# Output projections taken batch by batch with the stages behind them, and row maxima turned ahead of planned searches

**Profile.** How to read it: one execution, slowest core, us unless ns; L and a number is a source line. 1 busy time by engine, 2 the same in 40 slices (tenths; PEclk the granted TensorE clock), 3 DMA queues, 4 the chain that set the end, 5 groups by cost and what they waited for, 6 DMA issues and landing times. The chain is left out here.

```text
span 2378.8 us, 32621 instructions
## 1 busy us (share of the span) xinstructions
PE 1856.6 (78%) x10773; PEld 811.3 (34%) x10773; DVE 1635.0 (69%) x2675; ACT 1313.5 (55%) x2675; POOL 434.8 (18%) x559
## 2 busy tenths in 40 slices
PE   1673749999999999668475577773689999999974
PEld 0452302222222222136354452321234444444423
DVE  5885658999999999231797249994366666666613
ACT  1452517888888888624442524551346656566532
POOL 1002520000000000050000239992000000000002
PEclk9776959999999999969677568885889999999977
DMA  1000320101010100110000104444424333343121
GB/s 48 1 1 25 66 68 20 30 20 31 19 32 19 33 19 19 27 34 0 1 0 1 33 20 156 153 156 129 127 68 122 109 116 97 114 119 110 55 48 36
DMA packets 80716, 135.85 MB, mean 57 GB/s; under 512 B 16313, under 2 KB 65359, under 8 KB 72865
## 3 DMA queue, kind: packets, MB, share of 16 engines
q1 hardware_dynamic: 77900, 132.82, 19.4%
q10 hardware_dynamic: 2656, 1.05, 0.2%
HBM read 88.44 MB, written 45.38 MB: 56 GB/s over the span
## 5 line engine op out<-in xcount | busy, mean ns | idle before, releaser
L1336 ACT ACTIVATE p_probs<-banks 128x512 f32<-128x512 f32 (+3 forms) x1792 | 875.3, 554 | 321.2 <-PE banks L1241 309.7
L1241 PE MATMUL banks<-p_q,p_k 51*128 51x512 bf16 (+8 forms) x2560 | 709.6, 353 | 34.2 <-issue 18.9
L1296 DVE TENSOR_REDUCE p_rowmax<-banks 128x1 f32<-128x1024 f32 x512 | 602.3, 1220 | 55.6 <-PE banks L1217 41.9
L1217 PE MATMUL banks<-p_k,p_q 48*128 48x512 bf16 (+4 forms) x1792 | 527.4, 370 | 80.1 <-DMA p_k<-first_k_parts 30.7
L1300 DVE CUSTOM_DVE_ANT_0 p_masked_scores<-banks,p_unmasked 128x896 f32<-128x896 f32 (+7 forms) x512 | 381.1, 757 | 259.2 <-issue 205.5
L1259 PE MATMUL banks<-p_probs,p_v 128*32 128x512 f32 (+3 forms) x3584 | 433.1, 560 | 6.2 <-ACT p_outs L1309 5.4
L1241 PEld LDWEIGHTS banks<-p_q,p_k 51*128 51x128 bf16 (+2 forms) x2560 | 231.8, 97 | 524.2 <-ACT p_probs L1336 332.6
L1217 PEld LDWEIGHTS banks<-p_k,p_q 48*128 48x128 bf16 (+1 forms) x1792 | 130.1, 97 | 235.4 <-DVE p_rowmax L1296 70.8
L709 DVE TENSOR_TENSOR p_parts<-p_rest,p_parts 128x512 bf16<-128x512 f32 x96 | 134.5, 1401 | 21.6 <-ACT p_parts L729 19.3
L257 POOL TENSOR_TENSOR rstd<-var_eps,minus_half 128x8 f32<-128x8 f32 x28 | 45.9, 1639 | 539.5 <-DVE var_eps L235 539.5
L738 POOL TENSOR_TENSOR p_whole<-p_rot 128x512 f32<-128x512 f32 x80 | 128.2, 1603 | 68.3 <-DVE p_rot L703 38.4
(11 more groups left out here) (192 smaller groups left out, 2018.7 us busy)
## 6 DMA issues: line engine op xcount, KB each, us to landing
p_q<-second_q_parts SPq DMA_DIRECT2D x96, 320.0 KB
p_k<-second_k_parts SPq DMA_DIRECT2D x96, 320.0 KB
second_k_parts<-p_parts SPq DMA_DIRECT2D x32, 384.0 KB, 2.5
second_q_parts<-p_parts SPq DMA_DIRECT2D x32, 384.0 KB, 2.5
attention_out<-p_outs SPq DMA_DIRECT2D x256, 18.0 KB
p_k<-first_k_parts SPq DMA_DIRECT2D x64, 64.0 KB
p_o_t<-attention_out SPq DMA_DIRECT2D x32, 128.0 KB
first_k_parts<-p_parts SPq DMA_DIRECT2D x32, 96.0 KB, 1.9
```

The costliest lines, as they stand in the source:

```text
L1217: last = nc.tensor.matmul(big[:, find_bank(i, n) + half, 0:w], operand(qe, s, 0, j, r, q0, q0 + P), operand(ke, s, 0, j, r, c0, c0 + w), s ...
L1241: last = nc.tensor.matmul(big[:, score_bank(slot), c0 - half * BANK:BANK], operand(ke, s, c, j, r, kt * P, (kt + 1) * P), operand(qe, s, c ...
L1296: nc.vector.tensor_reduce(rowmax[:, x, at:at + 1], src[:, 0:w], AX.X, ALU.max, negate=True).then_inc(found, FOUND)
L1336: nc.scalar.activation(probs[:, n % PROBS, heads[u % HG], c0:BANK], big[:, score_bank(slot), c0:BANK], ACT.Exp, scale=scale).then_inc(exp_ ...
```

**Old kernel.**

| What | Value |
|---|---|
| busy share of the span: TensorE, VectorE, ScalarE, GpSimd | 78%, 69%, 55%, 18% |
| granted TensorE clock over the span | 0.874 |
| mean granted clock, 1011 to 1070 us and 2319 to 2379 us | 0.66 and 0.70 |
| two reciprocals 64x512 (project_out) | 6.55 us |
| one spreading matmul record 64x512, two for each product | 0.85 us apart |
| normal or addition, 128x1024, VectorE | 1.22 us |
| statistics of a batch: 8 bn_stats, 8 bn_aggr, one sum | 1.64 + 0.64 + 0.17 us |
| power of a batch, GpSimd | 1.64 us |
| `first_ffn`: 16 tiles normalised, ScalarE | 6.26 us |
| addition over 128x4096, GpSimd | 8.8 us |
| table load of the exponential, first in each attention | 1.28 us |

**Task.**

```python
x = x + 0.5 * L0_ffn(layernorm(x))    # FP4 quantised, 128 -> 352 -> 128
x = x + L0_attn(layernorm(x))         # below
x = x + 0.5 * L0_ffn(layernorm(x))
x = x + 0.5 * L1_ffn(layernorm(x))    # one linear layer: W plus a low-rank part, and a bias
x = x + L1_attn(layernorm(x))         # causal, 16 heads of 8 + 32, no bias
x = x + 0.5 * L1_ffn(layernorm(x))
return x

def L0_attn(x):                       # 16 heads of 8
    n = layer_norm(x, g1, beta1)
    q, k, v = rope(n @ Wq + bq), rope(n @ Wk + bk), n @ Wv + bv
    x = x + softmax(q @ k.T / sqrt(8)) @ v @ Wo + bo
    return x + relu(layer_norm(x, g2, beta2) @ W1 + b1) @ W2 + b2
```

**Change tried.**

- In TensorE's order of an attention, a turn is put where the planner had it among the finds of its gap; before, it came behind all of them. A small exponential runs at the start of each attention's ScalarE program.
- `project_out` and `first_ffn` become one stage, `first_out_and_ffn`; statistics run per batch, the feed-forward per 512 rows, and the stage also takes the statistics of `xs` that the FP4 stage behind it needs. `project_out`, `lora_linear` and `store` at the end become `second_out_and_lora`.
- The sums are kept as 64 partitions of 4 x 256 numbers, a quarter of a head's row on each partition, and inverted per batch.
- The biases bo and b2 are added by GpSimd in `first_prepare`.
- Both new stages are unrolled, where the old ones looped over two batches at a time.

In the diff, bodies that do what the old ones did, tiles and semaphores are left out.

```diff
+        class Statistics:
+            def __init__(self, name, src):
+                self.src = src
...
+            def moments(self, dve, b):
+                c = slice(b * TB, (b + 1) * TB)
+                for k in range(b * TB, (b + 1) * TB):
+                    nc.vector.bn_stats(stats[:, k, :], self.src[:, k, :]).then_inc(self.taken, 1)
+                dve.wait_ge(self.taken, (b + 1) * TB)
+                for k in range(b * TB, (b + 1) * TB):
+                    nc.vector.bn_aggr(moments[:, k, :], stats[:, k, :]).then_inc(self.gathered, 1)
+                dve.wait_ge(self.gathered, (b + 1) * TB)
+                nc.vector.tensor_scalar(var_eps[:, c], moments[:, c, 1], LN_EPS, None,
+                                        ALU.add).then_inc(self.variance_ready, 1)
+            def power(self, pool, b):
+                c = slice(b * TB, (b + 1) * TB)
+                pool.wait_ge(self.variance_ready, b + 1)
+                nc.gpsimd.tensor_tensor(rstd[:, c], var_eps[:, c], minus_half[:, c], ALU.pow).then_inc(self.rstd_ready, 1)
+            def offset(self, dve, b):
+                c = slice(b * TB, (b + 1) * TB)
+                dve.wait_ge(self.rstd_ready, b + 1)
+                nc.vector.scalar_tensor_tensor(shift[:, c], moments[:, c, 0], -1.0, rstd[:, c],
+                                               ALU.mult, ALU.mult).then_inc(self.shift_ready, 1)
...
-        def fp4_ffn():
+        def fp4_ffn(rows_known):
...
-            layer_stats(xs, LN_EPS)
+            if not rows_known:
+                layer_stats(xs, LN_EPS)
...
         def first_prepare(ys):
...
 
+                    @block.gpsimd
+                    def _(pool):
+                        for b in range(B):
+                            rows = slice(b * TB, (b + 1) * TB)
+                            pool.wait_ge(residual_done, (b + 1) * TB)
+                            nc.gpsimd.tensor_tensor(ys[:, rows, :], ys[:, rows, :], bo[:].unsqueeze(1).to_broadcast(
+                                [P, TB, D]), ALU.add).then_inc(biases_added, 1)
+                            nc.gpsimd.tensor_tensor(xs[:, rows, :], xs[:, rows, :], b2[:].unsqueeze(1).to_broadcast(
+                                [P, TB, D]), ALU.add).then_inc(biases_added, 1)
...
         def attention(a):
...
                         arrived[k] = act + 5500
+                        turn_at.append(f)
                         k += 1
...
-                            while f < late[u]:
-                                find(f)
-                                f += 1
-                            while k < turned[u]:
-                                turn_rowmax(k)
-                                k += 1
+                            while f < late[u] or k < turned[u]:
+                                if k < turned[u] and f >= turn_at[k]:
+                                    turn_rowmax(k)
+                                    k += 1
+                                else:
+                                    find(f)
+                                    f += 1
...
+                        act.wait_ge(started, 1)
+                        nc.scalar.activation(outs[0:1, 0, 0:1], ident[0:1, 0:1], ACT.Exp).then_inc(warmed, 1)
+                        act.wait_ge(warmed, 1)
...
-        def project_out(dst, wo_in, bo_in):
...
-        def first_ffn(ys):
...
+        class Projection:
+            def __init__(self, name, lb, dst, wo_in):
+                self.dst, self.wo_in = dst, wo_in
...
+            def load_weights(self, e):
+                e.dma_start(self.head_rows[:], t["head_rows"]).then_inc(self.weights_in, 16)
+                e.dma_start(self.wo[:], self.wo_in).then_inc(self.weights_in, 16)
+            def load_sums(self, e, b):
+                for g in range(NG):
+                    e.dma_start(self.sums[16 * g:16 * g + 16, b, :], out_dram_g[b * NG + g, V9 - 1].rearrange(
+                        "j (q n) -> (j q) n", q=4)).then_inc(self.sums_in[b], 16)
+            def load_rows(self, e, b):
+                for g in range(NG):
+                    e.dma_start(self.rows[32 * g:32 * g + 32, b, :], out_dram_g[b * NG + g, 0:8].rearrange(
+                        "d j s -> (d j) s")).then_inc(self.rows_in[b], 16)
+            def invert(self, dve, b):
+                dve.wait_ge(self.sums_in[b], NG * 16)
+                nc.vector.reciprocal(self.inverse[:, b, :], self.sums[:, b, :]).then_inc(self.inverted, 1)
+            def spread(self, pe, b):
+                if b == 0:
+                    pe.wait_ge(self.weights_in, 2 * 16)
+                pe.wait_ge(self.inverted, b + 1)
+                wait(pe, self.normalized, b)
+                for q in range(4):
+                    last = nc.tensor.matmul(big[:, q // 2, (q % 2) * QUARTER:(q % 2 + 1) * QUARTER], self.head_rows[:, q, :],
+                                            self.inverse[:, b, :], start=True, stop=True)
+                last.then_inc(self.spread_ready, 1)
+            def normalize(self, dve, b):
+                dve.wait_ge(self.spread_ready, b + 1)
+                dve.wait_ge(self.rows_in[b], NG * 16)
+                wait(dve, self.projected, b - 1)
+                nc.vector.tensor_tensor(self.normal[:, b % 2, :], self.rows[:, b, :], banks(0, 2),
+                                        ALU.mult).then_inc(self.normalized, 1)
+            def project(self, pe, b):
+                pe.wait_ge(self.normalized, b + 1)
+                wait(pe, self.added, b)
+                for k in range(TB):
+                    last = nc.tensor.matmul(big[:, 2 + k // 4, (k % 4) * D:(k % 4 + 1) * D],
+                                            self.normal[:, b % 2, k * P:(k + 1) * P], self.wo[:], start=True, stop=True)
+                last.then_inc(self.projected, 1)
+            def add(self, dve, b):
+                dve.wait_ge(self.projected, b + 1)
+                x8 = self.dst[:, b * TB:(b + 1) * TB, :]
+                nc.vector.tensor_tensor(x8, x8, big[:, 2:4, :].rearrange("p a (t d) -> p (a t) d", d=D),
+                                        ALU.add).then_inc(self.added, 1)
+                dve.wait_ge(self.added, b + 1)
+        def first_out_and_ffn(ys):
+            ph = phase()
+            NK = FF // P
+            CHUNKS = 2 * B
+            TURN, UP, DOWN = 4, 5, 7
+            with ExitStack() as local:
+                def lb(name, shape, dt=F32):
+                    return local.enter_context(nc.sbuf_tensor(ph + name, shape, dt))
...
+                out = Projection(ph, lb, ys, t["a1_wo"])
+                mid = Statistics(ph + "mid", ys)
+                end = Statistics(ph + "end", xs)
+                with nc.Block() as block:
+                    @block.sync
+                    def _(sp):
+                        out.load_weights(sp)
+                        out.load_rows(sp, 0)
+                        sp.dma_start(w1[:], t["a1_w1"]).then_inc(ffn_weights_in, 16)
+                        sp.dma_start(cols[:], t["a1_cols2"]).then_inc(ffn_weights_in, 16)
+                        sp.dma_start(w2[:], t["a1_w2"].rearrange("(k p) d -> p k d", p=P)).then_inc(ffn_weights_in, 16)
+                        for b in range(1, B):
+                            out.load_rows(sp, b)
+                    @block.scalar
+                    def _(act):
+                        def normalize(c):
...
+                        def copy(c):
...
+                        def relu(c):
...
+                        for b in range(B):
+                            out.load_sums(act, b)
+                        act.wait_ge(ffn_weights_in, 3 * 16)
+                        normalize(0)
+                        normalize(1)
+                        copy(0)
+                        for c in range(CHUNKS):
+                            if c + 1 < CHUNKS:
+                                copy(c + 1)
+                            relu(c)
+                            if c + 2 < CHUNKS:
+                                normalize(c + 2)
+                    @block.tensor
+                    def _(pe):
+                        def turn(c):
...
+                        def up(c):
...
+                        def down(c):
...
+                        for b in range(2):
+                            out.spread(pe, b)
+                            out.project(pe, b)
+                        pe.wait_ge(ffn_weights_in, 3 * 16)
+                        turn(0)
+                        for c in range(CHUNKS):
+                            if c + 1 < CHUNKS:
+                                turn(c + 1)
+                            up(c)
+                            if c:
+                                down(c - 1)
+                            if c < 2:
+                                out.spread(pe, c + 2)
+                                out.project(pe, c + 2)
+                        down(CHUNKS - 1)
+                    @block.vector
+                    def _(dve):
+                        def add(c):
...
```

(193 more changed lines are left out.)

142 lines of the change are left out of this document (54 added, 88 removed).

**Estimate beforehand.** The prediction took hand-overs between stages and engines, not one engine's work, to bound the kernel where the change acts. Its terms, -7.5 - 23 - 21 + 1 = -50.5 us, gave 2334 us, range 2320 to 2350.

**Outcome.** New time over old: 0.9757, so faster.

The changed kernel takes 2327.07 us (median of four runs, 2322.52 to 2328.98) against 2384.67 us before: the ratio is 0.9757, with a 95% interval of 0.9740 to 0.9774, or 57.6 us less. The profiled execution took 2326.98 us, its span is 2325.2 us. The forecast was 2334 us, between 2320 and 2350.

What follows compares the result with a forecast made beforehand.

Steps and rivals of the forecast that it cites:

- Row maxima: Both attentions: an earlier first turn hides its round trip behind searches, so each starts sooner, -3.5 and -4 us.
- 7.5 in all: Both attentions: TensorE work fills the rest, so the earlier starts shift the ends by 7.5 us together.
- First projection to the second FP4 stage: First fused stage: statistics overlap, two stage starts go, FP4 begins without statistics; 135.4 to 112 us, -23 us.
- a clean overlap: First fused stage: the better case, in which the overlap is clean, -30 us instead of -23.
- Second projection to the end: Second fused stage, 74.9 us before: four batches in a chain, three of four stores go early, -21 us.
- some 56 us: Second fused stage: length of the chain of four batches, each waiting on VectorE, ScalarE and TensorE in turn.
- First preparation: First preparation stage: GpSimd's eight additions of about 2.2 us end close to the block's end, +1 us.
- The way to slower: Both fused stages: batches wait for the previous power, TensorE's clock stays low; each grows 30 us, 2437 us; slower 0.02.

**Why the prediction was right, and which terms were not.**

The kernel takes 2327.07 us instead of 2384.67, and the forecast was 2334 us. The direction and the size came out, but two large terms were wrong in opposite directions, so that the total came out this close is in part luck. **The main cause of the 57.6 us is three savings: statistics and projections hidden in the first fused stage, the projection joined with the feed-forward (27.5 us between the profiles), row maxima turned ahead of searches (20.4 us by putting them back), and the second fused stage, the projection joined with the last linear layer and the store (11.8 us).** The second is shown by undoing it. Of the first, the statistics at its end are (9.0 us of the kernel's time by taking them out again); the rest of it and the third are durations of stages in two profiles, and no run undid the joining of the stages alone. In both joined stages the first normalised rows reach TensorE some 30 us sooner (25.1 us after the first load instead of 54.9, and 24.6 instead of 55.8).

- **Row maxima: right in mechanism, too small by two thirds.** A turn is the step on TensorE that makes a row of the maxima of a half (512 queries); finds are the searches for these maxima. The forecast took 3.5 and 4 us, the time that TensorE stood idle ahead of the first score of each attention. That was right for the starts: from the first find to the first score of the first attention 28.65 us instead of 32.56, and from the first load to the first score of the second 31.41 instead of 35.45. What failed is the step from there to "7.5 in all", which took the rest of both attentions as full of TensorE work. It holds for the first attention, where putting back all turns but the first cost nothing (682.40 against 682.22 us). In the second, half 3 had the same wait as the start: a turn that was ready stood behind six groups of finds, the copy of its row came 6.08 us after the maxima were split into parts, and TensorE stood idle for 4.12 us ahead of the half's first score; with the turn earlier that idle time is gone and half 3 is worth 4.9 us. It is not the longest delay that counts: in half 2 the copy came 7.80 us after the split and now comes after 2.42, and its first score gained nothing beyond what the start had. Some 5.4 us more came in steps of at most 1.3 us from half 4 on. With the first turn alone ahead of the finds the second attention took 668.04 us, with all of them 657.72, with none 673.42; the kernel took 2339.42, 2327.07 and 2347.44 us.
- **First projection to the second FP4 stage: right, forecast -23 us, measured -27.5.** The forecast gave -30 for a clean overlap. The chunks, 512 rows of the feed-forward each, ran at 7.69 us (1053.43 to 1061.12), close to the forecast's 8; the last two projections inside the feed-forward ended 51.4 us after the first load (1053.16), forecast 49; and the last statistics and hand-over took 5.4 us, not 7 (1104.27 to 1109.67). Taking only the statistics of the FP4 stage out of the fused stage again made the kernel 2336.06 us.
- **Second projection to the end: the right sign, half the size, forecast -21 us, measured -11.8.** The step that failed is "some 56 us" for a chain of four batches: the last store is issued 68.4 us after the first load (2252.60 to 2321.02). Before it was 77.3 us (2294.39 to 2371.71); the 74.9 us that the forecast took off from run to the first of the four stores. The first batch came 31.2 us sooner to its transposition, but from there to the last addition it is 43.8 us instead of 18.3, batch behind batch. One part of that is known. The forecast had no term for VectorE's shift (the step that makes -mean x power), which took 0.19 us for all four batches at once before. For one batch, 128x8 elements, it took 2.3 us whenever GpSimd's addition of 128x1024 started just ahead of it, and it stood on the chain three times. With these additions held back until the shift was made, the stage took 65.93 us instead of 72.60, and the kernel 2320.95 us. The rest of the miss, some 2.5 us (72.60 - 65.93 is 6.7 of the 9.2), was not parted. TensorE's clock is a candidate that no run tested: the granted clock was 0.56 from 2252 to 2290 us, where projecting a batch took 3.8 us; in the first fused stage, at 1038 and 1051 us, at a clock of 0.95 over 1030 to 1053 us, it took 2.05 us. The forecast's chain had no term for that.
- **First preparation: forecast +1 us, measured +3.5.** This stage now has GpSimd add two biases. The forecast looked at when these eight additions end; it did not see that VectorE's copies of 128x1024 stand still beside them (0.69 us alone, 1.74 to 2.65 us here). Without the additions the stage was back at 107.07 us. The kernel was not measurably shorter for it (2326.22 us), so this term cannot be carried to the total.
- **The way to slower did not come.** It let every batch wait for the power of the batch before and TensorE stay at its lower clock through the whole feed-forward. The first half of it is there: VectorE stood idle for the power of a batch three times in the second fused stage, 1.8 us each. The second half is not: the clock was 1.00 from 1053 to 1100 us.

Between the profiles the mistakes nearly cancel: -13 us in the attentions, -4.5 in the first fused stage, +9 in the second, +2.5 in the preparation, +2.6 in stages that were not changed. That the total was close says little for the terms.

**What to carry to other kernels.**

When an instruction that opens a round trip to other engines stands last in a group of independent work, look for the wait in every gap where that group is long, not at the start alone: here the later halves held 10 of the 20 us. Look at the instruction at the end of the round trip, not at its first step: a turn that came 5.4 us earlier after its split gained nothing where the score behind it waited for its row all the same. When a change puts GpSimd work beside VectorE work, price short VectorE instructions with two SBUF operands, and plain copies, at the length of the GpSimd instruction beside them, and start that one behind the short one. A stage gained in the profile is not yet gained in the kernel: 3.4 us less in the preparation left the time as it was.

**What the runs showed of the hardware.**

- VectorE's shift with both tensor operands in SBUF, 0.17 us alone, took 2.3 us when GpSimd's addition in SBUF had begun just before, and ended with it; at 1023.61 us in the first fused stage, when the addition was already 1.04 us old, it took 1.35 us. VectorE's additions with one operand in PSUM ran at 1.22 to 1.23 us beside such a GpSimd addition. The Trainium skill, "SBUF — State Buffer", section "Who interferes with whom", says: "A DVE instruction with two SBUF inputs contends with a GpSimd instruction that reads SBUF". The trace agrees, 2.30 against 0.17 us.
- VectorE's copy of 128x1024 floats within SBUF took 0.69 us alone and 1.74 to 2.65 us beside GpSimd's additions, which in turn took 2.8 instead of 2.35 us in the four cases where a copy ran just ahead. The same section of that page of the Trainium skill names plain copies among the instructions that can take the port pair shared with GpSimd, for the whole instruction; the trace agrees, 0.69 us without the additions and 2.19 us median with them.
- The timeline shows such a stall as a long VectorE instruction, so VectorE looks busy; only the form's own duration elsewhere (0.17 us) gives it away, and the chain of waits calls it "issue".
